# An expert layer's down product with the weights standing in the array, and its result turned back by TensorE

**Profile.** The page is one execution under the profiler, slowest core; times in us unless marked ns, Lnnn a source line. Parts: engine busy times, 40 slices in busy tenths (PEclk is TensorE's granted clock), DMA queues, the critical chain, the costliest instruction groups (busy, mean ns, idle before and its releaser), DMA issues. The chain is left out here.

```text
span 1666.7 us, 39919 instructions
## 1 busy us (share of the span) xinstructions
PE 1544.1 (93%) x14640; PEld 1349.3 (81%) x14640; DVE 872.6 (52%) x2553; ACT 869.8 (52%) x3300; POOL 772.6 (46%) x690
## 2 busy tenths in 40 slices
PE   6799999999999999999999997688979999999990
PEld 6678888888888888888888885577969999999990
DVE  2477777777877777778777776461021121110011
ACT  1367677677777776777767763322322332333220
POOL 0134343434443434344434341507786787786235
PEclk9789999999999999999999996689989999999995
DMA  9980000000000000000000001182232333333221
GB/s 251 283 257 2 1 0 0 0 0 0 0 0 0 0 0 0 0 0 0 0 0 0 1 2 37 24 264 64 70 80 70 80 94 71 79 94 74 57 61 41
DMA packets 101304, 85.67 MB, mean 51 GB/s; under 512 B 33032, under 2 KB 94981, under 8 KB 101252
## 3 DMA queue, kind: packets, MB, share of 16 engines
q1 hardware_dynamic: 60996, 58.11, 12.2%
q0 software_dynamic: 32768, 16.63, 4.9%
q10 hardware_dynamic: 7488, 10.23, 1.9%
HBM read 40.80 MB, written 42.76 MB: 50 GB/s over the span
## 5 line engine op out<-in xcount | busy, mean ns | idle before, releaser
L1288 ACT ACTIVATE arena<-bank,arena 82x82 f32<-82x82 f32 (+1 forms) x768 | 263.6, 358 | 117.6 <-DVE arena L1069 117.6
L640 POOL TENSOR_TENSOR arena<-arena 82x492 f32<-82x492 f32 x180 | 178.6, 1005 | 241.7 <-DVE arena L1079 241.7
L1466 PE MATMUL bank<-arena 128*104 128x192 f32 x1536 | 265.2, 329 | 0.0
L1466 PEld LDWEIGHTS bank<-arena 128*104 128x104 f32 x1536 | 245.3, 170 | 15.8 <-issue 15.8
L1262 ACT ACTIVATE arena<-bank 82x492 f32<-82x492 f32 (+1 forms) x318 | 151.0, 525 | 178.3 <-PE bank L829 107.7
L1446 PE MATMUL bank<-arena 128*128 128x208 f32 (+1 forms) x1536 | 234.6, 353 | 0.0
L1446 PEld LDWEIGHTS bank<-arena 128*128 128x128 f32 (+1 forms) x1536 | 203.1, 193 | 16.8 <-issue 16.4
L1405 POOL DMA_INDIRECT arena<-slots_out,from_slot_g x128 | 187.8, 1467 | 46.2 <-issue 44.3
L627 POOL TENSOR_TENSOR arena<-arena,con 82x2 f32<-82x2 f32 x128 | 89.1, 696 | 256.9 <-DVE arena L1035 256.9
L528 POOL DMA_INDIRECT slots_in<-arena,to_slot_g x128 | 180.7, 1412 | 49.2 <-issue 47.2
L1510 DVE SCALAR_TENSOR_TENSOR arena<-arena,h 82x192 f32<-82x192 f32 x64 | 22.5, 411 | 310.2 <-DMA arena<-slots_out,from_slot_g 310.2
(11 more groups left out here) (120 smaller groups left out, 2541.9 us busy)
## 6 DMA issues: line engine op xcount, KB each, us to landing
slots_in<-arena SPq DMA_DIRECT2D x1, 9984.0 KB, 33.5
slots_out<-arena SPq DMA_DIRECT2D x1, 9984.0 KB, 64.6
arena<-slots_in SPq DMA_DIRECT2D x64, 156.0 KB
slots_out<-arena ACTq DMA_DIRECT2D x64, 156.0 KB
arena<-in_wi SPq DMA_DIRECT2D x16, 384.0 KB, 5.9
arena<-in_wo_moe SPq DMA_DIRECT2D x8, 576.0 KB, 7.6
out<-arena SPq DMA_DIRECT2D x16, 240.0 KB
arena<-in_patchesT SPq DMA_DIRECT2D x2, 1296.0 KB, 11.2
```

The source lines that it names most:

```text
L640: P.tensor_tensor(rows, rows, inv, ALU.mult).then_inc(p1_made[u], 1)
L1288: op = A(dst[:, hd, :], bank[r][0:HT, n * w:(n + 1) * w], ACT.Exp, bias=nmax1[:, t, hd:hd + 1], accum_out=sum1[:, t, hd:hd + 1])
L1466: op = mm(y_banks[e % 2][0:CT, t * D:(t + 1) * D], hidT[e % 2][:, m, t * CT:(t + 1) * CT], wo_moe_s[e][:, m, :], start=(m == 0), stop=(m = ...
```

**Starting point.**

| | before |
|---|---|
| median of 3 runs | 1670.51 us (1664.18 to 1670.82) |
| profiled execution: its time, span | 1668.73 us, 1666.7 us |
| PE busy | 1544.1 us, 93% |
| PEld (weight loads) busy | 1349.3 us, 81% |
| DVE, ACT, POOL busy | 52%, 52%, 46% |
| L1466, the down product: PEld records | 1536, 245.3 us |
| L1446, the up product: PE records | 1536, 234.6 us |
| mean granted TensorE clock | 0.951 |

**Task.**

```python
# B = 32, T = 164, D = 192, E = 8 experts, top 2, G = 8 groups of S = 656 tokens, F = 768
logits = jnp.einsum('gsd,de->gse', xg, w_router)
gate, idx = jax.lax.top_k(jax.nn.softmax(logits, axis=-1), TOP_K)
...
expert_in = jnp.einsum('gsec,gsd->egcd', dispatch, xg)     # C = 205 slots for each expert of a group
h = jax.nn.relu(jnp.einsum('egcd,edf->egcf', expert_in, wi))
expert_out = jnp.einsum('egcf,efd->egcd', h, wo)           # the down product
out = jnp.einsum('gsec,egcd->gsd', combine, expert_out)
```

**Change tried.** The down product has the expert's weights standing in the array and the 208 slots running through, so it comes out turned: output columns on the partitions. Of the 192 output columns the first 128 take 6 products on the whole array. The other 64 take 6 products of 64 columns each, three for the upper half of PSUM's partitions (blocks m = 0 to 2 of the hidden values) and three for the lower (m = 3 to 5); the two partial sums lie one above the other. ScalarE copies this result to `yT`. In the next expert round, behind the up product, `back` turns it: for each tile of 104 slots a transpose of the first 128 columns, and a product with a constant of 128 x 64 (two identity matrices one above the other), which turns the other 64 and adds the two halves. ScalarE copies that and stores it as before.

In the stage of the sequences the signals of q and k are merged into one, some signals that nobody needs are dropped, and one small set-up copy goes from ScalarE to VectorE.

```diff
+C_STACK = C_HALF + 8
+C_ALL = C_STACK + 64
...
+    stacked = con[:, C_STACK:C_STACK + 64]
...
+    yT = [cut(128, 2 * SLOTS) for _ in range(2)]
...
-    full = {n: sem(f"{n}_in_psum") for n, _, _ in USES}
-    taken = {n: sem(f"{n}_taken") for n, _, _ in USES}
+    full = {n: sem(f"{n}_in_psum") for n, _, _ in USES if n not in ("q0", "q1")}
+    taken = {n: sem(f"{n}_taken") for n, _, _ in USES if n != "q1"}
+    for late, early in (("k0", "q0"), ("k1", "q1")):
+        full[early] = full[late]
+    taken["q1"] = taken["k1"]
...
-    turn_bank, hid_banks, y_banks, place_banks = bank[0], bank[1:5], bank[5:7], [bank[7], bank[7]]
+    turn_bank, hid_banks, yT_bank, y_bank, place_banks = bank[0], bank[1:5], bank[5], bank[6], [bank[7], bank[7]]
...
 # TensorE
             def down(g, e):
                 n = 8 * g + e
-                wait(pe, hid_taken, 4 * n + 4)
-                wait(pe, y_taken, n - 1)
+                wait(pe, yT_taken, n)
+                for m in range(FM):
+                    if m in (0, 2, 4, 5):
+                        wait(pe, hid_taken, 4 * n + {0: 1, 2: 2, 4: 3, 5: 4}[m])
+                    mm(yT_bank[:, 0:SLOTS], wo_moe_s[e][:, m, 0:128], hidT[e % 2][:, m, :], start=(m == 0), stop=False)
+                for m in range(3):
+                    for half in range(2):
+                        op = mm(yT_bank[64 * half:64 * half + 64, SLOTS:2 * SLOTS], wo_moe_s[e][:, m + 3 * half, 128:D],
+                                hidT[e % 2][:, m + 3 * half, :], start=False, stop=(m == 2))
+                op.then_inc(yT_full, 1)
+
+            def back(g, e):
+                n = 8 * g + e
+                wait(pe, yT_taken, n + 1)
+                wait(pe, y_taken, n)
                 for t in range(2):
-                    for m in range(FM):
-                        op = mm(y_banks[e % 2][0:CT, t * D:(t + 1) * D], hidT[e % 2][:, m, t * CT:(t + 1) * CT],
-                                wo_moe_s[e][:, m, :], start=(m == 0), stop=(m == FM - 1))
+                    tr(y_bank[0:CT, t * D:t * D + 128], yT[e % 2][:, t * CT:(t + 1) * CT], ident)
+                    op = mm(y_bank[0:CT, t * D + 128:(t + 1) * D],
+                            yT[e % 2][:, SLOTS + t * CT:SLOTS + (t + 1) * CT], stacked, start=True, stop=True)
                 op.then_inc(y_full, 1)
...
                     if ahead or e + 1 < E:
                         up(*after(g, e, 1))
+                    if behind or e > 0:
+                        back(*before(g, e))
                     down(g, e)
...
             group_loop(pe, body)
+            back(G - 1, E - 1)
...
 # ScalarE
             def down(g, e):
                 n = 8 * g + e
+                act.wait_ge(yT_full, n + 1)
+                A(yT[e % 2], yT_bank[:, 0:2 * SLOTS], ACT.Copy).then_inc(yT_taken, 1)
+
+            def back(g, e):
+                n = 8 * g + e
                 act.wait_ge(y_full, n + 1)
 
                 wait(act, y_out[e % 2], 64 * g + 16 * (e // 2))
-                A(y[e % 2].rearrange("p t d -> p (t d)"), y_banks[e % 2][0:CT, 0:2 * D], ACT.Copy).then_inc(y_taken, 1)
+                A(y[e % 2].rearrange("p t d -> p (t d)"), y_bank[0:CT, 0:2 * D], ACT.Copy).then_inc(y_taken, 1)
                 act.wait_ge(y_taken, n + 1)
                 dst = rows[n] if isinstance(n, int) else rows[bass.ds(n, 1)].rearrange("a p t d -> (a p) t d")
                 act.dma_start(dst, y[e % 2]).then_inc(y_out[e % 2], 16)
...
+    c[p, C_STACK + p % 64] = 1.0
```

More of the change, by code:

```diff
@@ L64 @@
 C_HALF = C_BASE + 128
-C_ALL = C_HALF + 8
+C_STACK = C_HALF + 8
+C_ALL = C_STACK + 64
 USES = ([("scores0_0", 0, 0), ("probs1T_0", 3, 3), ("probs1T_1", 3, 4), ("q1", 2, 5), ("k1", 2, 6), ("probs1T_2", 3, 3), ("probs1T_3", 3, 4)]
@@ L270, in program @@
     patches_in = [sem(f"patches{c}_in") for c in range(3)]
-    text_in = sem("text_in")
     zeros_out = sem("zeros_out")
@@ L274, in program @@
     vec_setup = sem("vec_setup")
-    act_setup = sem("act_setup")
     tok_full = sem("tok_full")
     tok_taken = sem("tok_taken")
-    h_emb = [sem("h_first_emb"), sem("h_emb")]
+    h_emb = [sem("h_first_emb"), sem("h_other_emb_and_text")]
     stats_made = [sem(f"stats{n + 1}_made") for n in range(4)]
@@ L289, in program @@
     p0_made = [sem(f"p0_{u}_made") for u in range(4)]
-    p1_made = [sem(f"p1_{u}_made") for u in range(6)]
+    p1_made = {u: sem(f"p1_{u}_made") for u in (0, 1, 3, 5)}
     proj_bias_added = sem("proj_bias_added")
@@ L319, in program @@
     hid_taken = sem("hid_taken")
+    yT_full = sem("yT_full")
+    yT_taken = sem("yT_taken")
     y_full = sem("y_full")
@@ L602, in _ @@
             for b0 in range(8, B, 8):
-                load_text(b0, text_in)
+                load_text(b0, h_emb[1])
             place_patches(sp, 1)
@@ L639, in over_sum1 @@
                 rows, inv = p1_rows(u)
-                P.tensor_tensor(rows, rows, inv, ALU.mult).then_inc(p1_made[u], 1)
+                op = P.tensor_tensor(rows, rows, inv, ALU.mult)
+                if u in p1_made:
+                    op.then_inc(p1_made[u], 1)
             def body(i):
@@ L736, in _ @@
             pe.wait_ge(vec_setup, 2)
-            pe.wait_ge(act_setup, 1)
             pe.wait_ge(x_made[0], 1)
@@ L746, in _ @@
             for m in range(2):
-                q_op = rest(bank[0], wq_s, 0, x1T, 0, 2, m)
+                rest(bank[0], wq_s, 0, x1T, 0, 2, m)
                 k_op = rest(bank[1], wk_s, 0, x1T, 1, 2, m)
-            q_op.then_inc(full["q0"], 1)
             k_op.then_inc(full["k0"], 1)
@@ L819, in probs1 @@
                     b = free(f"probs1T_{u}")
-                    wait(pe, p1_made[u], at(-2))
-                    if u in (2, 4):
-                        wait(pe, p1_made[u + 1], at(-2))
+                    wait(pe, p1_made[u if u < 2 else u | 1], at(-2))
                     for j in range(6):
@@ L895, in body @@
                     for m in range(2):
-                        q_op = rest(q_bank, w_attn_s, 0, x3T, 0, 2, m)
+                        rest(q_bank, w_attn_s, 0, x3T, 0, 2, m)
                         k_op = rest(k_bank, w_attn_s, D, x3T, 1, 2, m)
-                    q_op.then_inc(full["q1"], 1)
                     k_op.then_inc(full["k1"], 1)
@@ L975, in body @@
                     for m in range(2):
-                        q_op = rest(q_bank, wq_s, 0, x1T, 0, 2, m)
+                        rest(q_bank, wq_s, 0, x1T, 0, 2, m)
                         k_op = rest(k_bank, wk_s, 0, x1T, 1, 2, m)
-                    q_op.then_inc(full["q0"], 1)
                     k_op.then_inc(full["k0"], 1)
@@ L1020, in _ @@
             dve.wait_ge(consts_in, CONSTS)
+            V.tensor_copy(ident_bf[:, :], ident[0:HT, 0:HT])
             V.tensor_copy(mask_bf[:, :], con[0:HT, C_MASK:C_MASK + 4 * HT]).then_inc(vec_setup, 1)
@@ L1088, in over_sum1 @@
                 rows, inv = p1_rows(u)
-                V.tensor_tensor(rows, rows, inv, ALU.mult).then_inc(p1_made[u], 1)
+                op = V.tensor_tensor(rows, rows, inv, ALU.mult)
+                if u in p1_made:
+                    op.then_inc(p1_made[u], 1)
             def take_probs(name, dst, src, at):
@@ L1135, in body @@
                 if isinstance(i, int) and i == 3:
-                    dve.wait_ge(h_emb[1], 96)
-                    dve.wait_ge(text_in, 48 * len(TEXT_ROWS))
+                    dve.wait_ge(h_emb[1], 96 + 48 * len(TEXT_ROWS))
                 if runs(i, 0):
@@ L1150, in body @@
                     for odd in range(2):
-                        op = V.scalar_tensor_tensor(
+                        V.scalar_tensor_tensor(
                             out=q1p[:, odd, :, :],
@@ L1155, in body @@
                             in1=q_bias[:, odd, :].unsqueeze(2).to_broadcast([DH, 2, T]), op0=ALU.mult, op1=ALU.add)
-                    op.then_inc(taken["q1"], 1)
                     need(dve, "k1", at)
@@ L1257, in _ @@
             act.wait_ge(consts_in, CONSTS)
-            A(ident_bf[:, :], ident[0:HT, 0:HT], ACT.Copy).then_inc(act_setup, 1)
             def take(name, dst, src, at):
@@ L1471, in after, with before @@
                 return (g, e + k) if e + k < E else (g + 1, e + k - E)
+            def before(g, e):
+                return (g, e - 1) if e else (g - 1, E - 1)
             turn(0, 0)
```

**Estimate beforehand.** TensorE, busy 60.00 of 60.00 us, was taken to set the pace in the experts' stage. 0.13 us in each of 64 experts (8 us) plus 1.5 us at the end: 1670.5 + 9.8, predicted 1680 us, range 1661 to 1691.

**Effect.** New time over old: 1.0194, so slower.

The changed kernel takes 1700.68 us (median of 4 runs, 1695.84 to 1704.61) against 1668.53 us before (with a fourth run, 1666.54 us, beside the three of the table above, whose median was 1670.51 us): the ratio is 1.0194, with a 95% interval of 1.0158 to 1.0231. It is slower by 32 us, where 9.8 us were forecast, and lies above the range. The profiled execution after has a span of 1693.7 us, 27.0 us more than before. It was the fastest of its four runs (1695.84 us), so some 5 of the 32 us stand in no profile.

A forecast was written before the change was run, and what follows sets the result against it.

The forecast's parts named there:

- the tail: End of the experts' stage: the last expert's copy and way back stand in the open, 1.5 us more.
- The cost of a round: TensorE's work for one expert, start to start of the matmuls: 7.82 us before, 0.13 us more after, 64 times.
- the new down product: Down product in each expert: about 3.45 us against 3.98, that is 0.5 us less, including changes of array mode.
- The way back: Added in each expert: two transposes of about 0.11 us and four short records of 0.09 us, 0.58 us together.
- The turn behind the column halves: TensorE's 0.36 us turn in each expert: leaving a split a second time adds some 0.05 us.
- The net: Sum of the changes on TensorE in each of 64 experts: 0.13 us more, 8 us in all.
- The way to a faster kernel: Experts' stage: splits cost nothing, down 3.2 us, back 0.45 us, 0.3 us less an expert, 1653 us; faster had 0.19.
- ScalarE's added reads and writes: Experts' stage: two more reads and writes change nothing, ScalarE working 19.25 us while TensorE is busy 60.00 of 60.00.
- Merged signals in the stage of the sequences: The batch stage, before the experts: merging its signals was put at zero.

**Why the prediction was right in its direction and wrong in its size.**

The changed kernel was forecast at 1680 us, 9.8 us more than before, and took 1700.68 us, 32 us more. What the forecast had priced, the rounds and the tail, came to 8 us (6 and 2.1) in the profile, so its direction was no luck; some 24 us more came from where it had nothing in its sum.

**The main cause.** The output of each group's last expert now leaves for HBM late (5.58 us behind TensorE's next turn instead of 0.85 us), because its way back stands behind the next expert's up product. GpSimd's gather of the group's rows starts later with it (7.89 us behind that turn instead of 4.05), and with it the combination and the store; the next group's first loads stand behind that store in SyncE's queue, where the kernel before had no time to spare. TensorE waits 3.7 to 4.1 us at four boundaries and then works for some microseconds at a lower granted clock (0.70 on average over 5.6 us): 24.9 us against 1.0 us before. Three runs show it. With the old down product and only this output late the kernel took 1690.16 us, with waits of 3.2 to 4.0 us at the same four places. With the new products and only this way back moved ahead of the up product it took 1677.29 us. With the new products and the next group's first two loads put ahead of the store it took 1665.09 us. The same order gave 1651.99 us in the old kernel, which took 1668.00 us without it, because it also removes a wait of over 11 us that both kernels had at the third group; so of the 36 us that it gave the changed kernel some 20 us are the loss explained here.

**The cost of a round: right.** The forecast said that the new down product would take 3.45 us instead of 3.98, because changing between a whole and a split array costs time both ways; it took 3.47 us. The way back was put at 0.58 us and took 0.55 us. The turn behind the column halves grew from 0.36 to 0.42 us, where 0.05 us was forecast. The net was put at 0.13 us a round and was 0.10 us, about 6 us in 64 rounds. The 0.13 us come of rounding: the forecast's own terms (3.45 and 0.58 and 0.05 less 3.98) add up to 0.10 us. The weight loads in the changed kernel's timeline show the changes of mode:

```profile
1350.47 0.90 PEld L1471 LDWEIGHTS bank<-arena 128*64 128x64 f32 x12 [0.25 <-issue]
1351.68 0.38 PEld L1438 LDWEIGHTS bank<-con,arena 104*128 104x128 f32 x4 [0.30 <-issue]
...
1354.32 1.00 PEld L1448 LDWEIGHTS bank<-arena 64*128 64x128 f32 x12 [0.25 <-issue]
1355.58 0.13 PEld L1480 LDWEIGHTS bank<-con,arena 128*104 128x104 f32 x1 [0.25 <-issue]
```

Into the column halves, out of them, into the row halves and out of them, the weight side stands idle for 0.25 to 0.30 us each time; between two phases on the whole array (turn and up, back and down) it doesn't. The round before had two such changes, the round after has four. The Trainium skill, "TensorEngine Tiling (Array Packing)", Key Properties, says that changing the tiling mode drains TensorE; the trace agrees, as far as the idle weight side of 0.25 to 0.30 us at each change shows it.

**The way to a faster kernel: didn't happen.** The forecast had 1653 us for the case that neither split costs anything, with 3.2 us for the down product and 0.45 us for the way back. They took 3.47 and 0.55 us, near the terms of the forecast's sum, which had charged the changes between whole and split array.

**The step that failed: what lies outside the round.** The forecast said that ScalarE's added reads and writes change nothing, since ScalarE was busy for a third of the time and TensorE for all of a stretch of 60 us, and it summed TensorE's terms alone. For ScalarE's throughput that holds. But the change also makes each expert's output leave 4.7 us later, more than half a round, and the forecast never followed that output to those who wait for it: the wait at the boundary between groups stood at nothing in its sum. The trace of the old kernel had the sign of it: one boundary wait of 0.82 us, and a load issued 5.02 us ahead of its turn, with nothing to spare. The missing term is 23.9 us. The tail was put at 1.5 us and measured 2.1 us.

**Merged signals in the stage of the sequences: put at zero, and not settled.** The first expert round began 1.2 us earlier in the changed kernel (1086.1 us against 1087.3). In the three profiled executions with the old signals it began at 1086.9 to 1087.8 us; in the three with the merged ones at 1086.1, 1090.0 and 1093.4 us, and no run changed the signals alone.

**What to carry to other kernels.**

When a stage's result is taken one step later, follow the result of the last step of each group to everyone who waits for it, and compare the delay with the slack at the next group, not with the busy shares. A queue that works in order turns a late store into a late load of something unrelated: issue the loads that the busiest engine waits for ahead of a store that must wait itself. Here that order, two loads moved, was worth 16 us in the old kernel and 36 us in the new one, more than the products under discussion. And a price for splitting the array should hold the change of mode in and out: here the new down product, half of it in 12 paired records of 208 columns, saved 0.51 us against the old one, and the way back with the dearer turn cost 0.61 us.

**What the runs showed of the hardware that was not expected.**

- A wait of about 4 us cost about half as much again: the four waits were 15.6 us long and cost 24.9 us. A wait of 4.09 us was followed by an up product of 5.16 us instead of 3.48, at a mean granted clock of 0.70. The clock still read 1.00 during the wait itself and fell to 0.50, its lower level, only after work had begun again.
- Column halves with all 128 rows in use run two at a time as well as row halves do: 12 records of 208 columns took 1.21 us (1358.39 to 1359.60), 0.10 us each, where a whole record of the same width took 0.19 us (2.26 us for 12). The 12 records of the up product in row halves took 1.26 us from the start of their weight loads to the next phase (1354.32 to 1355.58).
